# Mixture-of-experts tail: the last two tiles' results reach their tokens by one-hot products instead of a scatter, half of the weighing on TensorE, four result buffers

### Which function is being tuned?

```python
# x: (8, 128, 128) = 1024 tokens of width 128; ctx_1024 of the same shape
x = x + xattn(layernorm(x), ctx, ctx, ...)      # channel attention, two sets of weights
n = layernorm(x)
probs = softmax(n @ router_w.T, axis=-1)        # 8 experts
token_probs, probs_idx = top_k(probs, 2)
gates = sum(token_probs[..., None] * one_hot(probs_idx, 8), axis=-2)
out = 0
for e in range(8):
    h = gelu(n @ wg_w[e].T + wg_b[e]) * (n @ w1_w[e].T + w1_b[e])     # 512 wide
    out = out + (h @ w2_w[e].T + w2_b[e]) * gates[..., e]
x = x + out
```

### What was edited?

- Tiles 21 and 22 are no longer scattered (`SENT = 21`, `LATE = 2`). Rows of zeros are scattered to their pairs' places instead (`clear`), issued by GpSimd where the loop has no more gathers.
- Their results reach the tokens on TensorE: VectorE makes for each late tile a matrix of 128 x 1024 that holds the gate where a row's token number meets the column (`late_ones`), and TensorE multiplies it by `y` into PSUM (`late`).
- The gates of the late rows come from the unnormalised probabilities, which now travel with the token rows (136 elements a row instead of 128); the store of the tokens thus waits for the exponentials too. The gates are worked out (`late_gates`) behind the `hT` products of tile 21 and ahead of the bias add of tile 20.
- `y` has four buffers instead of two (`YB = 4`).
- Half of the tokens (batches 2, 3, 6 and 7) are weighed and added on TensorE, with diagonal matrices of the gates that ScalarE makes, and are copied out and stored by ScalarE; the other half on VectorE alone. GpSimd adds nothing any more.

```diff
--- before.py
+++ after.py
@@ -49,8 +49,12 @@
 XG = 4
 LG = 4
 GN = 2
+YB = 4
 GB = B // GN
 SLOTS = 4
+DW = D + E
+LATE = 2
+SENT = T - LATE
 
 
 
@@ -66,7 +70,7 @@
             return nc.dram_tensor(name, shape, dt, kind="Internal").ap()
 
 
-        tokens_dram = dram("tokens_dram", [P * B, D])
+        tokens_dram = dram("tokens_dram", [P * B, DW])
         results_dram = dram("results_dram", [PAIRS + T * P, D])
 
 
@@ -118,7 +122,7 @@
         rsum = sb("rsum", [D, GN, 2 * GB])
         sT = sb("sT", [D, GN, 2, GB, HD])
         blk = sb("blk", [D, GN, 2, GB, D])
-        xn2 = sb("xn2", [P, B, D])
+        xn2 = sb("xn2", [P, B, DW])
         xcT = xs
 
 
@@ -158,13 +162,22 @@
 
         w_all = sb("w_all", [P, E, W3])
         ws = sb("ws", [P, SLOTS, W3])
-        xg = sb("xg", [P, XG, D])
+        xg = sb("xg", [P, XG, DW])
         xT = sb("xT", [D, 2, P])
         act = sb("act", [P, 2, FC, P])
         hT = sb("hT", [P, 2, FC, P])
-        y = sb("y", [P, 2, D])
+        y = sb("y", [P, YB, D])
         res = cc[:, 0:B * K * D].rearrange("p (b k d) -> p b k d", b=B, k=K)
         fin = xn
+        base = sb("base", [P, 2, 2, D])
+        tok_no = sb("tok_no", [P, B, P], F16)
+        nothing = sb("nothing", [P, D])
+        late_i = sb("late_i", [P, LATE], I32)
+        late_tok = sb("late_tok", [P, LATE])
+        late_sum = sb("late_sum", [P, LATE])
+        late_gate = sb("late_gate", [P, LATE])
+        late_one = sb("late_one", [P, LATE, B, P])
+        diag = sb("diag", [P, 4, K, P])
 
 
         ps = st.enter_context(nc.psum_tensor("ps", [P, 8, 512], F32))
@@ -186,6 +199,7 @@
         def up_of(k):
             return ps[:, 3 + k % 3, 0:P]
 
+        SUM = [ps[:, 2 * i:2 * i + 2, 0:D] for i in range(4)]
         pX = ps[:, 6, 0:P]
         pY = ps[:, 7, 0:D]
 
...
@@ -254,15 +265,18 @@
             tokens = tokens_dram.rearrange("(n b) d -> n b d", b=B)
             for g in range(GN):
                 sp.wait_ge(xn2_done, GB * (g + 1))
+                sp.wait_ge(pexp_done, g + 1)
                 gs = slice(g * GB, (g + 1) * GB)
                 sp.dma_start(tokens[:, gs, :], xn2[:, gs, :]).then_inc(tokens_out, 16)
 
-            sp.wait_ge(scattered[0], 16 * ((T + 1) // 2))
-            sp.wait_ge(scattered[1], 16 * (T // 2))
+            for i in range(YB):
+                sp.wait_ge(scattered[i], 16 * ((SENT - 1 - i) // YB + 1))
+            for j in range(LATE):
+                sp.wait_ge(cleared[j], 16)
             rows_of = results_dram[0:PAIRS, :].rearrange("(n b k) d -> n b k d", b=B, k=K)
             for i in range(0, 4, 2):
                 sp.dma_start(res[:, 2 * i:2 * i + 2], rows_of[:, 2 * i:2 * i + 2]).then_inc(res_in[i], 16)
-            for i in range(4):
+            for i in range(0, 4, 2):
                 sp.wait_ge(fin_done[i], 1)
                 sp.dma_start(out[2 * i:2 * i + 2].rearrange("b n d -> n b d"), fin[:, 2 * i:2 * i + 2, :]).then_inc(out_done, 16)
             sp.wait_ge(out_done, 64)
@@ -321,6 +335,10 @@
                 pool.tensor_tensor(nmr[:, gs], mean[:, gs], rstd[:, gs], ALU.mult).then_inc(nmr_done, 1)
 
 
+            pool.memset(nothing[:], 0.0).then_inc(nothing_done, 1)
+            pool.iota(tok_no[:], [[1, B], [B, P]], base=0, channel_multiplier=0,
+                      allow_small_or_imprecise_dtypes=True).then_inc(tok_no_done, 1)
+
             def gather(t):
                 if t >= XG:
                     pool.wait_ge(xT_ps, t + 1 - XG)
@@ -330,23 +348,26 @@
             def scatter(t):
                 pool.wait_ge(y_done, t + 1)
                 pool.indirect_dma_start(results_dram, bass.IndirectOffsetOnAxis(ap=dst_i[:, t:t + 1], axis=0),
-                                        y[:, t % 2, :], None).then_inc(scattered[t % 2], 16)
+                                        y[:, t % YB, :], None).then_inc(scattered[t % YB], 16)
+
+            def clear(j):
+                pool.wait_ge(nothing_done, 1)
+                pool.indirect_dma_start(results_dram, bass.IndirectOffsetOnAxis(ap=dst_i[:, SENT + j:SENT + j + 1], axis=0),
+                                        nothing[:], None).then_inc(cleared[j], 16)
 
             pool.wait_ge(src_done, 1)
             pool.wait_ge(tokens_out, 32)
             for t in range(XG):
                 gather(t)
-            for t in range(T + 2):
+            for t in range(SENT + 2):
                 if t + XG < T:
                     gather(t + XG)
+                elif t + XG < T + LATE:
+                    clear(t + XG - T)
                 if t == 2:
                     pool.wait_ge(dst_done, 1)
                 if t >= 2:
                     scatter(t - 2)
-
-
-            add_second(pool, 0)
-            add_second(pool, 1)
 
 
         @block.scalar
@@ -404,12 +425,12 @@
             for g in range(GN):
                 sc.wait_ge(nmr_done, GN + g + 1)
                 for b in range(g * GB, (g + 1) * GB):
-                    sc.activation(xn2[:, b, :], x1[:, b, :], ACT.Identity, bias=nmr[:, b:b + 1],
+                    sc.activation(xn2[:, b, 0:D], x1[:, b, :], ACT.Identity, bias=nmr[:, b:b + 1],
                                   scale=rstd[:, b:b + 1]).then_inc(xn2_done, 1)
             for g in range(GN):
                 gs = slice(g * GB, (g + 1) * GB)
                 sc.wait_ge(scaled, g + 1)
-                sc.activation(prob[:, gs], prob[:, gs], ACT.Exp).then_inc(pexp_done, 1)
+                sc.activation(xn2[:, gs, D:DW], prob[:, gs], ACT.Exp).then_inc(pexp_done, 1)
 
             sc.activation(act[:, 0, 0, 0:1], minus_half[:, 0:1], ACT.Gelu)
 
@@ -433,17 +454,24 @@
                 if t + 2 < T:
                     transposed(t + 2)
 
-            sc.wait_ge(scattered[0], 16 * ((T + 1) // 2))
-            sc.wait_ge(scattered[1], 16 * (T // 2))
+            for i in range(YB):
+                sc.wait_ge(scattered[i], 16 * ((SENT - 1 - i) // YB + 1))
+            for j in range(LATE):
+                sc.wait_ge(cleared[j], 16)
             rows_of = results_dram[0:PAIRS, :].rearrange("(n b k) d -> n b k d", b=B, k=K)
             for i in range(1, 4, 2):
                 sc.dma_start(res[:, 2 * i:2 * i + 2], rows_of[:, 2 * i:2 * i + 2]).then_inc(res_in[i], 16)
 
             sc.wait_ge(gate_done, 1)
-            for i in range(4):
-                sc.wait_ge(res_in[i], 16)
-                sc.mul(res[:, 2 * i, 1, :], res[:, 2 * i, 1, :], gate[:, 1, 2 * i:2 * i + 1])
-                sc.mul(res[:, 2 * i + 1, 1, :], res[:, 2 * i + 1, 1, :], gate[:, 1, 2 * i + 1:2 * i + 2]).then_inc(second_gated, 1)
+            for i in (1, 3):
+                for b in (2 * i, 2 * i + 1):
+                    for k in range(K):
+                        sc.mul(diag[:, 2 * (i // 2) + b % 2, k, :], ident[:], gate[:, k, b:b + 1]).then_inc(diag_done, 1)
+            for i in (1, 3):
+                sc.wait_ge(summed, i // 2 + 1)
+                sc.copy(fin[:, 2 * i:2 * i + 2, :], SUM[i]).then_inc(fin_done[i], 1)
+                sc.wait_ge(fin_done[i], 1)
+                sc.dma_start(out[2 * i:2 * i + 2].rearrange("b n d -> n b d"), fin[:, 2 * i:2 * i + 2, :]).then_inc(out_done, 16)
 
 
         @block.vector
@@ -700,18 +728,42 @@
             k = mark(v.scalar_tensor_tensor(out=pad[:], in0=INV, scalar=-1.0, in1=pad[:], op0=ALU.add, op1=ALU.add))
             after(k)
             v.tensor_copy(dst_i[:], pad[:]).then_inc(dst_done, 1)
+            v.wait_ge(dst_done, 1)
+            step(v.tensor_scalar(late_i[:], dst_i[:, SENT:T], 1, None, ALU.logical_shift_right))
+            v.tensor_copy(late_tok[:], late_i[:])
             v.wait_ge(gathered[0], 16)
             stage(1, expert_of(v, 1))
 
             def results(t):
                 v.wait_ge(y_ps, t + 1)
-                if t >= 2:
-                    v.wait_ge(scattered[t % 2], 16 * (t // 2))
-                v.tensor_tensor(y[:, t % 2, :], pY, ws[:, t % SLOTS, B2:W3], ALU.add).then_inc(y_done, 1)
-
+                if t >= YB:
+                    v.wait_ge(scattered[t % YB], 16 * (t // YB))
+                v.tensor_tensor(y[:, t % YB, :], pY, ws[:, t % SLOTS, B2:W3], ALU.add).then_inc(y_done, 1)
+
+            def late_slot(j):
+                return (SENT + j - 1) % XG
+
+            def late_gates():
+                v.wait_ge(tok_no_done, 1)
+                for j in range(LATE):
+                    v.wait_ge(gathered[late_slot(j)], 16 * ((SENT + j - 1) // XG + 1))
+                for j in range(LATE):
+                    k = mark(v.tensor_reduce(late_sum[:, j:j + 1], xg[:, late_slot(j), D:DW], AX, ALU.add))
+                after(k)
+                step(v.reciprocal(late_sum[:], late_sum[:]))
+                for j in range(LATE):
+                    k = mark(v.tensor_tensor(late_gate[:, j:j + 1], xg[:, late_slot(j), D:DW][:, bass.ds(es[SENT + j], 1)],
+                                             late_sum[:, j:j + 1], ALU.mult))
+                after(k)
+
+            def late_ones(j):
```

(72 more changed lines are left out.)

### What does the profiler show before the change?

One profiled execution on the slowest core, in us unless ns is written; L12 is line 12 of the kernel. 1 busy time (PEld: TensorE's weight loads), 2 busy tenths in 40 slices (PEclk: granted clock), 3 DMA queues, 4 the chain that ended last, 5 costly groups with the idle time before them and its releaser, 6 DMA issues.

```text
span 119.1 us, 2540 instructions
## 1 busy us (share of the span) xinstructions
PE 97.3 (82%) x824; PEld 83.1 (70%) x824; DVE 90.5 (76%) x291; ACT 58.3 (49%) x161; POOL 63.2 (53%) x76
## 2 busy tenths in 40 slices
PE   6999979987786899999999999999995999810000
PEld 2357629944336799999999999999985999810000
DVE  5799994688965799999999998999857996540190
ACT  0459435597003766655555666666651555300160
POOL 7670000440077777777777778877776333450050
PEclk9999999999999999999999999999999999997555
DMA  2999999923001111211111121111133100005724
GB/s 61 299 396 425 414 418 418 398 92 118 6 22 32 34 47 47 50 44 47 56 58 41 43 50 51 45 44 34 40 52 54 45 25 22 28 25 87 280 66 118
DMA packets 7024, 13.78 MB, mean 116 GB/s; under 512 B 1153, under 2 KB 4354, under 8 KB 7010
## 3 DMA queue, kind: packets, MB, share of 16 engines
q1 hardware_dynamic: 4560, 9.73, 21.9%
q0 software_dynamic: 1472, 3.02, 9.8%
q10 hardware_dynamic: 978, 0.86, 2.4%
HBM read 11.05 MB, written 2.56 MB: 114 GB/s over the span
## 4 chain that ended last, share of the span: by engine, by line
PE 55%; DMA 18%; DVE 14%; issue 4%; ACT 2%; POOL 2%; SPq 1%; DVEq 0%
PE ps L874 15%; PE ps L870 15%; PE ps L884 14%; DMA results_dram<-y,dst_i 9%; DMA cc<-results_dram 4%; PE ps L806 3%; DMA xg<-tokens_dram,src_i 3%; DMA xs<-x 3%; PE ps L860 2%; POOL rstd L311 2%; PE ps L755 2%; PE ps L820 1%; PE ps L852 1%; DVE stats L513 1%; DVE xn L743 1%
## 5 line engine op out<-in xcount | busy, mean ns | idle before, releaser
L429 ACT ACTIVATE act<-ps,ws 128x128 f32<-128x128 f32 x92 | 33.6, 367 | 24.0 <-PE ps L870 20.4
L874 PE MATMUL ps<-xT,ws 128*128 128x128 f32 x184 | 35.8, 277 | 1.6 <-DVE hT L720 1.6
L720 DVE SCALAR_TENSOR_TENSOR hT<-ps,ws,act 128x128 f32<-128x128 f32 x92 | 31.4, 350 | 7.0 <-ACT act L429 1.6
L870 PE MATMUL ps<-xT,ws 128*128 128x128 f32 x184 | 35.7, 276 | 0.4 <-ACT xT L420 0.4
L332 POOL DMA_INDIRECT results_dram<-y,dst_i x23 | 26.6, 1157 | 14.4 <-DVE y L710 9.8
L327 POOL DMA_INDIRECT xg<-tokens_dram,src_i x23 | 26.2, 1138 | 14.1 <-DVE src_i L685 7.4
L874 PEld LDWEIGHTS ps<-xT,ws 128*128 128x128 f32 x184 | 27.9, 192 | 1.9 <-DVE hT L720 1.8
L870 PEld LDWEIGHTS ps<-xT,ws 128*128 128x128 f32 x184 | 27.9, 192 | 0.6 <-issue 0.6
L692 DVE COPY ws<-w_all 128x1672 f32 x23 | 24.0, 1046 | 2.0 <-DMA xg<-tokens_dram,src_i 1.0
L884 PE MATMUL ps<-ws,hT 128*128 128x128 f32 x184 | 24.4, 276 | 0.4 <-DVE y L710 0.4
L884 PEld LDWEIGHTS ps<-ws,hT 128*128 128x128 f32 x184 | 22.4, 192 | 0.6 <-DVE y L710 0.6
(11 more groups left out here) (131 smaller groups left out, 84.4 us busy)
## 6 DMA issues: line engine op xcount, KB each, us to landing
w_all<-wpack SPq DMA_DIRECT2D x8, 836.0 KB, 13.7
cc<-ctxn SPq DMA_DIRECT2D x2, 256.0 KB, 4.8
cc<-ctxT SPq DMA_DIRECT2D x1, 512.0 KB, 5.7
tokens_dram<-xn SPq DMA_DIRECT2D x2, 256.0 KB, 2.0
cc<-results_dram SPq DMA_DIRECT2D x2, 256.0 KB, 4.7
cc<-results_dram ACTq DMA_DIRECT2D x2, 256.0 KB, 5.0
out<-xn SPq DMA_DIRECT2D x4, 128.0 KB, 1.8
xg<-tokens_dram,src_i POOLq DMA_INDIRECT x23, 3.2
```

The source lines that it names most:

```text
L429: sc.activation(act[:, t % 2, c, :], gate_of(FC * t + c), ACT.Gelu, bias=ws[:, t % SLOTS, 2 * F + c:2 * F + c + 1]).then_inc(act_done, 1)
L720: v.scalar_tensor_tensor(out=hT[:, t % 2, c, :], in0=up_of(FC * t + c), scalar=ws[:, t % SLOTS, 2 * F + FC + c:2 * F + FC + c + 1], in1=ac ...
L870: pe.matmul(gate_of(k), ws[:, w, c * P:(c + 1) * P], xT[:, q, :], start=True, stop=True).then_inc(gate_ps, 1)
L874: pe.matmul(up_of(k), ws[:, w, F + c * P:F + (c + 1) * P], xT[:, q, :], start=True, stop=True).then_inc(up_ps, 1)
```

### What were the times without the change?

| what | value |
|---|---|
| median of 3 runs | 120.02 us (120.0 to 120.78) |
| the profiled execution | 120.8 us, span 119.1 us |
| PE busy | 97.3 us (82%) |
| DVE busy | 90.5 us (76%) |
| ACT busy | 58.3 us (49%) |
| POOL busy | 63.2 us (53%) |
| chain that ended last, by engine | PE 55%, DMA 18%, DVE 14%, issue 4% |
| mean granted TensorE clock, 98 to 105 us and 105 to 119 us | 1.00 and 0.62 |

### Faster or slower?

Run time went down by 4.1%.

The changed kernel takes 115.35 us (median of 4 runs, 115.03 to 115.87) against 120.36 us for the kernel before, run beside it: a ratio of 0.9587, 95% interval 0.9528 to 0.9646. The profiled execution took 115.08 us, its span is 113.3 us (before 119.1). Ratios and their intervals are taken from fast runs alone (none over 1.5% above the fastest of its kernel) and medians and ranges from all runs, so a ratio need not be the quotient of two medians. Line 741 is now the bias add, 947 the down product, 966 the late products, 982 the products with the diagonals.

The account below looks back on a forecast made before the run. TensorE bounds the tile loop, then one chain: last scatter lands, results are read back, added and stored. Savings of 3.9 + 0.7 = 4.6 us gave 115.4 us, 113.6 to 118.0 in 8 of 10 cases.

Parts of the forecast that it names:

- The hole in the loop: Tile loop: the bias add at 89.81 us waited 1.84 us for a scatter; four buffers remove it, about 1.8 us.
- The scatter that is waited for: Tail: read-back waits for tile 20's scatter, not tile 22's; landed near 104.3 instead of 108.19 us, 3.9 us earlier, hole counted.
- The late gates and the one-hot matrix: VectorE ahead of tile 20's bias add: one-hot some 1.2 us, five small operations another 1.2; add ends near 101.3 us.
- The read-back: Tail, after the last awaited scatter: keeps its 5.2 us and ends near 109.6 us.
- The work after the read-back: Additions after the last read-back, half now over TensorE: some 1.9 us instead of 2.6, 0.7 us less.
- The added work fits beside the read-back: Tail: gates end near 106.7 us, late products and base additions near 108.3, eight diagonals near 109.6.
- The later store of the tokens and the zero scatters lie in slack: Token store and zero scatters: claimed to lie in slack; no size given.
- The way to the other side: Gather stalls TensorE (1.8 us), tile 20's scatter slow (1.6), final products held on half-clock TensorE (3 more): 121.8 us; slower chance 0.04.

### Why was the prediction right?

The forecast was 115.4 us, from a sum of 4.6 us saved; measured were 115.35 us and 5.0 us saved (120.36 less 115.35). The main cause is that the chain at the end no longer waits for the last tile's scatter, and that the loop no longer waits for a result buffer: the scatter that the read-back waits for lands at 103.52 us instead of 108.19, 4.67 us of the 5.8 us by which the span shrank in the profiled runs (120.78 and 115.08 us; the medians differ by 5.0). Taken one after the other, four buffers give 2.0 us (118.48 us); the late products on top of them 1.9 us (116.57 us); the split of the weighing on top of both 1.2 us (115.35 us).

- **The hole in the loop: right.** One bias add's wait for a scatter was to go, 1.8 us. Four buffers alone gave 2.0 us by the medians and 2.4 us in the profiled runs, where 0.65 us of waiting ahead of tile 22's bias add went with them (it followed tile 21's after 1.54 us instead of 2.19); and the changed kernel put back to two buffers took 117.46 us, 2.1 us more (1.7 without its longest run), with a bias add waiting 1.62 us for a scatter at 89.98 us. It was to be seen in the profile before: one gap of 4.61 us among steps of 2.79, with a DMA as releaser.
- **The scatter that is waited for: the mechanism right, two sizes off.** The read-back was to wait for tile 20's scatter instead of tile 22's, and that was to land at 104.3 us; it landed at 103.52. The late gates and the one-hot matrix ahead of tile 20's bias add were put at 2.4 us; they delayed it by 1.25 us (3.48 us from tile 19's bias add to tile 20's, 2.23 before), since the one-hot matrix took 0.81 us, not 1.2, and the small operations began while the down product of tile 20 still ran. Against that the scatter took 3.38 us, in the upper half of the 2.23 to 3.85 taken.
- **The read-back: near.** It was taken as unchanged. From the landing of the last scatter to the last read-back it took 5.90 us, 5.57 before.
- **The work after the read-back: too small a term, the reason incomplete.** Weighing half of the tokens on TensorE was to save 0.7 us. From the last read-back to the last result it took 1.67 us; 1.9 were forecast, 2.57 measured before, so 0.9 us. Another 0.6 us, which the forecast did not have, comes behind the last result: from there to the end of the span it is 2.2 us instead of 2.8. The five profiled kernels with two queues of two stores need 2.2 to 2.3 us there, the three with one queue of four 2.7 to 2.8; the stores were not changed by themselves. Put back to the old weighing and its one queue of stores, the changed kernel took 116.57 us, 1.2 us more. That the split of the weighing saves time was taken as a term of its own, and it is not one. With all tiles scattered and the split kept the kernel took 118.43 us, no better than without the split (118.48 us): TensorE idled 6.21 us before the final products and ran them at a granted clock of 0.51 (1.2 GHz), 3.75 us for 16. With 24 products ahead of them whose result nobody reads it took 117.35 us and the 16 took 2.26 us, at a granted clock of 1.00 (2.4 GHz). In the changed kernel the late products stand in that place: TensorE is busy for 4.56 us of the 5 us before 108 us, and its granted clock stays at 0.99 to 1.00. The Trainium skill, TensorE: Matmul & The Clock Gate, section "What's actually happening", names two states of TensorE, 1.2 GHz when idle and 2.4 GHz when busy; by that rule the trace agrees, with a granted clock of 0.51 behind 6.21 us of idle time and of 0.99 behind the late products.
- **The added work fits beside the read-back: right, and with more room than forecast.** The diagonals were to end near 109.6 us, with the read-back; they ended at 107.2, the late products and the base additions at 106.7 (108.3 forecast), and VectorE got the first read-back at 107.85. With the late gates moved behind tile 20's bias add the kernel took 114.53 us, 0.8 us less, and its chain then ran over tile 22's down product, the late products and the final products on TensorE without a pause. That row began 0.63 us later than in the changed kernel (102.57 against 101.94 us) and let the last copy start 0.70 us earlier (110.02 against 110.72), so the room in the changed kernel is about 1.3 us.
- **The later store of the tokens and the zero scatters lie in slack: right.** Both zero scatters had been issued by 96.3 us, 3.8 us ahead of tile 20's scatter, and the stores of the tokens were issued at 27.7 and 28.1 us instead of 25.5 and 27.3, while the first gather was issued at 32.9 us instead of 33.1 and the first bias add ran at 42.90 instead of 43.21.
- **The way to the other side came only in small part.** It was a slow transfer that stalls TensorE through a gather, a slow scatter of tile 20, and final products on a TensorE at half clock. From 80 to 97 us TensorE was busy for 17.00 of 17 us; tile 20's scatter took 3.38 us instead of the 3.85 feared; and the final products ran at half clock only with the late products left out.

That the total came out within 0.1 us of the forecast is partly luck: the overrated late gates (1.2 us too long) and the extra 0.3 us at the loop's start went against a slow scatter and a read-back 0.3 us longer, the end behind the read-back gave more than forecast, and the forecast started from 120.02 us where the runs beside the changed kernel had 120.36.

### What carries over to other kernels?

Where a read-back waits for a row of scatters, only the last one counts: work that reaches its place in another way for the last tiles hides behind the transfer, and what stands on an engine ahead of the last scattered tile's result is paid until another chain takes over (here 1.25 us of delay, of which the order of two calls gave back 0.8). Look for single waits on a buffer that stand out from a regular loop; here two among 23 bias adds cost some 2 us together. Products placed on TensorE in a tail are cheap only if something keeps it busy up to them: the same 16 took 2.26 or 3.75 us. Whoever reuses `late_gates` must mend it: it reads row slot `(SENT + j - 1) % XG` while the gathers put tile t into slot `t % XG`, so late tiles with real pairs get the gates of other rows. `(SENT + j) % XG` would be the same amount of work (it was not run).

### What was not expected?

The time of one scatter of 128 rows from issue to landing differs by more than any small operation of the tail. For tile 20 it was 3.85 us in the kernel before, 3.38 in the changed one, 3.27 with the old weighing and at most 2.26 with two buffers (issued at 102.45 us, read-back issued at 104.71); tile 22's took 2.23 or 2.24 us in all four kernels that scatter it. The Trainium skill, DMA: Bandwidth & Descriptors, section "Anatomy of one DMA — SWDGE (gpsimd) path", gives such a transfer a fixed part of about 2.0 us, most of it the receipt of the write; the shortest of these, 2.23 us, agree with that, and the longest lies 1.6 us above it. What makes some slow was not tried. A hole like the one in the loop hangs on it, but not on it alone. These rows of GpSimd in the kernel before are, in turn, the scatter of tile 13, a gather and the scatter of tile 14:

```profile
82.81 0.99 POOL L332 DMA_INDIRECT results_dram<-y,dst_i  x1 [0.30 <-DVE y L710]
84.10 1.19 POOL L327 DMA_INDIRECT xg<-tokens_dram,src_i  x1 [0.30 <-issue]
85.60 0.99 POOL L332 DMA_INDIRECT results_dram<-y,dst_i  x1 [0.30 <-DVE y L710]
```

Tile 14's result was there at 82.58 us, its scatter was issued 3.0 us later and took 4.12 us, and with two buffers tile 16's bias add, due at 87.99, had to wait for it. An earlier issue was not tried either. The 116.23 to 118.86 us of the two-buffer kernel may be the mark of slow scatters; that is a guess.
